# One decoder layer in one kernel: step stores moved to GpSimd's queue, beside a new front, cross maxima, head scratch layout and expert dispatch

## The chip, the cores and the metric

One core of one Trainium2 chip runs the whole program. The metric is device time in microseconds, the median of several executions; lower is better.

## What is computed

The layer is post-norm: self-attention, cross-attention, then a feed-forward of eight experts of which each token takes one.

```python
x = layernorm(x + self_attn(x))                 # x: (2, 1024, 512), 16 query heads, 4 key heads, 32 wide
x = layernorm(x + cross_attn(x, ctx, mask))     # ctx: (2, 2048, 512); score = -1e9 where mask == 1
logits = x @ router_w + router_b                # 8 experts
gate, idx = softmax(logits).max, .argmax
x = layernorm(x + gate * (x @ expert_w[idx] + expert_b[idx]))
```

The mask keeps some 1,500 to 2,048 keys forbidden, so that most groups of 256 keys hold nothing to attend to. The kernel finds for each batch the one group that matters (a general branch handles the rest).

## The kernel before, in words

Work is written out by hand, engine by engine, with semaphores; there is no scheduler. It is cut into units: units 0 to 15 are self-attention (512 queries x 4 heads x 1,024 keys, in eight steps of 128 keys), units 16 to 31 are cross-attention (two steps of 128 keys each). So there are 160 steps, 128 of self and 32 of cross.

A step holds on TensorE four score tiles (L1019, or L1023 with a mask matmul L1025 in cross), four tiles of the maxima pass for a group of tiles 13 steps ahead in self and 3 ahead in cross (`max_tile`: L1000; in cross two L1005 and a mask matmul L1008 that adds the mask times -2^100), the products with the values (L1041), and every second step the sums (L1051). ScalarE does the exponentials (L843), VectorE the maxima (`max_part`: L1291, L1293), GpSimd adds probabilities of two steps (`pair_sum`, L708). `JOB`s fill the gaps at places given by `fillers()`: projections of queries (`Q`), keys (`K`, `CK`) and values, output projections (`WO`, `XWO`, L1128), transposes and router logits (`RO`, L1141). The maxima tiles of cross use two PSUM banks. In units 15 to 31 the inverse of the sums is taken directly (L1381), two of four parts a step.

A Q, K or CK job ends on ScalarE (`high`, L792: the high part) and VectorE (`low`, L1308: the rest), into one of two buffers `hi`/`lo`; `store_head` on SyncE's queue waits for it and stores three parts to DRAM (L361 for Q); `load_queries` (L376) and `load_keys` (L380) fetch them back as 96 rows, head by head. `high` and `low` wait for the stores of two jobs before.

The front, ahead of step 0, has the first jobs and 13 groups of maxima (`FRONT`). GpSimd meanwhile zeroes the expert scratch `xs_sc` (L679). After the last step the jobs in `LAST` finish cross-attention; its rows are normalised by GpSimd (L690). VectorE then works out each token's slot, GpSimd scatters all 16 row tiles to `xs_sc` (L766), SyncE loads tiles of one expert back (L637), TensorE transposes them (L1249) and multiplies by that expert (L1265, L1267), and GpSimd scatters the results to `out` (L772).

Of the kernel before, what the change touches and what calls it, by code (L numbers as in the profile page):

```python
# [5 lines left out]
F32 = mybir.dt.float32  # L6
# [8 lines left out]
ds = bass.ds  # L15
# [11 lines left out]
ZT = -(-XT // 8)  # L27
R = 3 * DH
ROW = D + 4
# [38 lines left out]
def slot(s):  # L68
# [10 lines left out]
FRONT = [("K", 0), ("Q", 0), ("K", 1), ("Q", 1), ("V", 0), ("V", 1), ("Q", 2), ("g", 0), ("g", 1), ("K", 2), ("g", 2), ("g", 3),  # L79
         ("V", 2), ("g", 4), ("g", 5), ("K", 3), ("g", 6), ("g", 7), ("V", 3), ("T", 0), ("g", 8), ("g", 9), ("g", 10), ("g", 11), ("g", 12)]  # L80
# [3 lines left out]
def fillers():  # L84
# [12 lines left out]
    for v in range(3, 16):  # L97
        put(v - 3, 0, 1, ("Q", v))
# [37 lines left out]

def stored(n):

    return 48 * len(range(n % 2, n + 1, 2)) if n >= 0 else 0
# [21 lines left out]
def bank_users():  # L161
# [9 lines left out]
    for g in range(13):  # L171
        for j in range(4):
            tile(4 * g + j, BANK_A + j % 2)
# [12 lines left out]
    return bank, prev, job_after, jobs_done  # L186


MAX_BANK, MAX_PREV, JOB_AFTER, JOBS_DONE = bank_users()
# [8 lines left out]
def decoder_layer(nc, x, xT, ctxT, mask, wqT, bq, wkT, bk, wvT, bv, woT, bo,  # L198
                  xwqT, xbq, xwkT, xbk, xwvT, xbv, xwoT, xbo, rw, rb, ew, eb, out):
    with ExitStack() as ctx:  # L200
# [6 lines left out]
        def dram(name, shape, dt=F32):  # L207
# [4 lines left out]
        q_sc = dram("q_sc", (32 * 4 * R, 512))  # L212
        k_sc = dram("k_sc", (B * HKV * R, S))
# [3 lines left out]
        xs_sc = dram("xs_sc", (8 * ZT * P, ROW))  # L217
# [13 lines left out]
        hi = area[:, 6144:7168].bitcast(F32R).rearrange("p (r t) -> p r t", r=2)  # L231
        lo = area[:, 7168:8192].bitcast(F32R).rearrange("p (r t) -> p r t", r=2)
        probs = [area[:, 8192 + n * 2048:10240 + n * 2048].rearrange("p (h t) -> p h t", h=4) for n in range(3)]
        mb = area[:, 14336:16384]
        kst = sb("kst", [P, 4 * S], F32R)
# [7 lines left out]
        xty = sb("xty", [P, NT, ROW])  # L243
        xt = [xty[:, 4 * t:4 * t + 4, :].rearrange("p i n -> p (i n)")[:, 0:2048].rearrange("p (k t) -> p k t", k=KC) for t in range(4)]
# [10 lines left out]
        zeros = pc[:, 0:ROW]  # L255
# [12 lines left out]
        minus1, eps_s = sb("minus1", [P, 1]), sb("eps_s", [P, 1])  # L268
# [15 lines left out]
        slotf, slot_u = sb("slotf", [P, NT]), sb("slot_u", [P, NT], U32)  # L284
        tile_e, tile_f = sb("tile_e", [1, XT, E]), sb("tile_f", [1, XT])
        tile_i, tile_u = sb("tile_i", [1, XT], I32), sb("tile_u", [1, XT], I32)
        number, steps, iotaT = sb("number", [P, NT], I32), sb("steps", [P, NT]), sb("iotaT", [1, XT])


        xs = [atta[:, n * ROW:(n + 1) * ROW] for n in range(XB)]  # L290
        xsT = atta[:, XB * ROW:XB * ROW + 2 * D].rearrange("p (n k t) -> p n k t", n=2, k=KC)
# [20 lines left out]
            mi_mm mi_free j_hi st0 st1 k_ld0 k_ld1 k_ld2 k_ld3 q_ld0 q_ld1 q_ld2  # L312
            a_mm a_red afin mrow sc exp pv dadd den oev lev
# [4 lines left out]
            f_w0 f_w1 f_w2 f_w3 f_w4 f_w5 f_w6 f_w7 f_l f_ex f_sel f_cum f_slot f_te f_ebz f_ebi f_ebs f_ebd f_zero f_sc  # L318
# [18 lines left out]

        def residual(job):
            return job[1] * 4 + job[2] + (0 if job[0] == "WO" else 16)

        def out_row(r):

            return xres[:, r % 4, :] if r < 16 else xty[:, r - 16, 0:D]

        @block.sync
        def _(sp):
            xT_r = xT.rearrange("(k p) t -> p k t", p=P)
            sp.dma_start(wkv[:, :, 0:P], wkT.rearrange("(k p) n -> p k n", p=P)).then_inc(s["w_k"], 16)
            sp.dma_start(xt[0], xT_r[:, :, 0:512]).then_inc(XTS[0], 16)
            sp.dma_start(wq[:, :, 0:P], wqT[:, 0:P].rearrange("(k p) n -> p k n", p=P)).then_inc(s["w_q0"], 16)  # L350

            def store_head(job):
                kind, a = job
                n = HEADNO[job]
                sp.wait_ge(s["mi_free"], JOB[job] + 1)
                parts = (hi, lo, hi) if kind != "Q" else (hi, hi, lo)
                for c, part in enumerate(parts):
                    src = part[:, n % 2, :].bitcast(F32)
# [9 lines left out]
            def stores_done(job):  # L368
                n = HEADNO[job]
                sp.wait_ge(s[f"st{n % 2}"], stored(n))  # L370
# [1240 lines left out]
```

## Time and profile before

| | |
|---|---|
| median of 3 runs | 1305.95 us (1303.01 to 1307.42) |
| profiled execution, its own time | 1302.8 us |
| its span | 1301.1 us |
| outside the span | 1.7 us |
| TensorE / VectorE / ScalarE / GpSimd busy | 1120.7 / 621.5 / 557.7 / 607.1 us |
| mean granted TensorE clock | 0.919 |

Times are in us from the start of the span. Busy shares are means over stages with different limits: which wait ends last in a stage has to be read there. In a row of a stretch the engines stand in the order PE (TensorE's matmuls), PEld (its weight loads), DVE (VectorE), ACT (ScalarE), POOL (GpSimd).

### The profile page before, as it was taken

What the parts mean: (1) busy time and instruction counts of PE and PEld (TensorE: products, weight loads), DVE (VectorE), ACT (ScalarE), POOL (GpSimd) and SP (SyncE); (2) the same over time, 40 slices, a digit from 0 to 9 for tenths busy, and PEclk for the clock granted to TensorE, in tenths of its full rate; (3) what the DMA queues carried; (4) which work ended last, traced back from release to release, by engine and by line L of the source; (5) the groups of instructions that cost most, each with busy time, mean ns of one, the idle gap of its engine ahead of it and who ended that gap; (6) DMA issues with size and microseconds to landing.
All of it is one profiled execution on the core that took longest, in us unless ns stands there. A gap on an engine that the chain in (4) does not pass through costs nothing.

```text
span 1301.1 us, 15466 instructions
## 1 busy us (share of the span) xinstructions
PE 1120.7 (86%) x5002; PEld 542.0 (42%) x5002; DVE 621.5 (48%) x1094; ACT 557.7 (43%) x1161; POOL 607.1 (47%) x494
## 2 busy tenths in 40 slices
PE   6389999999999989999998988988698898671997
PEld 3245444444434434444644434443344453340443
DVE  0156666664545655445455304553464564231454
ACT  0001787775757545544344564442243453210211
POOL 4000666666635646544396664361535363644122
PEclk9676999999999989999998999989898999575998
DMA  8562433443434321354251332313633221116231
GB/s 319 181 172 93 137 119 108 120 142 107 131 120 154 89 57 36 90 181 136 66 166 34 87 118 61 82 58 103 190 99 98 57 50 34 33 43 234 70 110 65
DMA packets 84484, 141.49 MB, mean 109 GB/s; under 512 B 12499, under 2 KB 25427, under 8 KB 84395
## 3 DMA queue, kind: packets, MB, share of 16 engines
q1 hardware_dynamic: 73644, 116.93, 30.2%
q0 software_dynamic: 4544, 14.77, 3.0%
q10 hardware_dynamic: 6208, 8.72, 2.0%
q8 instruction: 44, 0.72, 0.2%
q14 instruction: 44, 0.35, 0.1%
HBM read 89.43 MB, written 51.74 MB: 109 GB/s over the span
## 4 chain that ended last, share of the span: by engine, by line
PE 63%; DMA 11%; DVE 9%; POOL 7%; issue 4%; ACT 3%; SPq 1%; POOLq 0%; DVEq 0%; ACTq 0%
PE ps L1000 10%; PE ps L1041 9%; PE ps L1096 8%; PE ps L1128 7%; PE ps L1019 7%; PE ps L1265 5%; PE ps L1051 4%; POOL area L708 4%; DMA q_sc<-area 4%; DVE m_part L1291 3%; DMA k_sc<-area 3%; PE ps L1005 2%; DMA qst<-q_sc 2%; PE ps L1008 2%; PE ps L1025 1%
## 5 line engine op out<-in xcount | busy, mean ns | idle before, releaser
L708 POOL TENSOR_TENSOR area<-area 128x512 f32<-128x512 f32 x320 | 398.8, 1278 | 391.9 <-PE ps L1041 391.8
L843 ACT ACTIVATE area<-ps 128x512 f32<-128x512 f32 x640 | 346.0, 599 | 250.0 <-PE ps L1019 152.1
L1291 DVE TENSOR_REDUCE m_part<-ps 128x1 f32<-128x512 f32 x512 | 325.4, 683 | 103.1 <-PE ps L1000 100.9
L1000 PE MATMUL ps<-kst,qst 96*128 96x512 f32 x512 | 249.4, 491 | 50.7 <-DVE m_part L1291 36.4
L1019 PE MATMUL ps<-qst,kst 97*128 97x512 f32 x512 | 189.2, 413 | 1.6 <-ACT area L843 1.4
L1000 PEld LDWEIGHTS ps<-kst,qst 96*128 96x128 f32 x512 | 99.9, 196 | 198.1 <-DVE m_part L1291 106.5
L1041 PE MATMUL ps<-area,vall 128*32 128x512 f32 x1280 | 177.4, 627 | 0.0
L1293 DVE TENSOR_REDUCE m_part<-ps 128x2 f32<-128x512 f32 x128 | 85.7, 682 | 76.1 <-PE ps L1008 76.0
L1019 PEld LDWEIGHTS ps<-qst,kst 97*128 97x128 f32 x512 | 98.1, 193 | 40.8 <-ACT area L843 18.4
L1005 PE MATMUL ps<-kst,qst 96*128 96x256 f32 x256 | 76.6, 383 | 36.3 <-DMA qst<-q_sc 11.5
L702 POOL TENSOR_TENSOR atta<-atta,dn 128x512 f32<-128x512 f32 x17 | 21.6, 1270 | 174.5 <-DVE dn L1381 174.5
L1051 PE MATMUL ps<-area,ones 128*32 128x512 f32 x640 | 86.5, 614 | 0.3 <-POOL area L708 0.3
L1096 PE MATMUL ps<-xty,area 128*128 128x512 f32 x160 | 76.6, 623 | 9.5 <-DMA xty<-xT_dram 8.3
L1023 PE MATMUL ps<-qst,kst 97*128 97x512 f32 x128 | 79.8, 655 | 5.2 <-ACT area L843 5.2
L1005 PEld LDWEIGHTS ps<-kst,qst 96*128 96x128 f32 x256 | 49.6, 209 | 65.5 <-issue 22.8
L1265 PE MATMUL ps<-area,atta 128*128 x160 | 73.9, 605 | 0.0
L1128 PE MATMUL ps<-atta 128*128 128x512 f32 x128 | 62.4, 637 | 8.0 <-POOL atta L702 6.8
L877 ACT ACTIVATE pc<-area,minus 128x256 bf16<-128x256 int32 x128 | 64.3, 515 | 1.0 <-DMA area<-mask_dram 1.0
L1096 PE MATMUL ps<-xty,atta 128*128 128x512 f32 x128 | 60.8, 619 | 1.3 <-DVE area L1308 1.3
L1381 DVE RECIPROCAL dn<-dn 128x128 f32<-128x128 f32 x68 | 59.0, 913 | 0.0
L1128 PE MATMUL ps<-area,atta 128*128 128x512 f32 x128 | 58.1, 596 | 0.6 <-DVEq L1337 0.6
L772 POOL DMA_INDIRECT out_dram<-vall,atta x20 | 19.7, 985 | 82.1 <-DVE vall L1565 82.1
(156 smaller groups left out, 1098.5 us busy)
## 6 DMA issues: line engine op xcount, KB each, us to landing
q_sc<-area SPq DMA_DIRECT2D x96, 256.0 KB
qst<-q_sc SPq DMA_DIRECT2D x32, 768.0 KB, 6.2
area<-mask_dram SPq DMA_DIRECT2D x64, 256.0 KB, 3.8
xs_sc<-pc POOLq DMA_DIRECT2D x8, 774.0 KB, 12.5
atta<-xs_sc SPq DMA_DIRECT2D x20, 258.0 KB, 2.7
xres<-x_dram SPq DMA_DIRECT2D x16, 256.0 KB, 4.7
x_sc<-xres SPq DMA_DIRECT2D x16, 256.0 KB, 2.1
xres<-x_sc SPq DMA_DIRECT2D x16, 256.0 KB, 3.0
```

The costliest lines, as they stand in the source:

```text
L708: nc.gpsimd.tensor_tensor(probs[slot(2 * q)][:, h, :], probs[slot(2 * q)][:, h, :], probs[1][:, h, :], ALU.add).then_inc(s["dadd"], 1)
L843: nc.scalar.activation(probs[slot(n)][:, h, :], ps[:, (4 * n + h) % 3, :], ACT.Exp, scale=SCALE).then_inc(s["exp"], 1)
L1000: last = mm(ps[:, bank, :], qst[0:R, u % 3, h, i * P:(i + 1) * P], kst[0:R, k * S + half * 512:k * S + half * 512 + 512], start=True, stop ...
L1005: mm(ps[:, bank, i * GK:(i + 1) * GK], qst[0:R, u % 3, h, (2 * f + i) * P:(2 * f + i + 1) * P], kst[0:R, k * S + h * GK:k * S + (h + 1) * ...
L1019: mm(ps[:, bank, :], kst[0:R + 1, k * S + c * P:k * S + (c + 1) * P], qst[0:R + 1, u % 3, h, :], start=True, stop=True)\
L1041: last = mm(ps[h * DH:(h + 1) * DH, BANK_O, :], v, probs[slot(n)][:, h, :], start=(c == 0), stop=(c == chunks(u) - 1), skip_group_check=True)
L1051: last = mm(ps[h * DH:(h + 1) * DH, BANK_L, :], ones[:, 0:DH], probs[slot(2 * q)][:, h, :], start=(c == 0), stop=(c == chunks(u) - 2), ski ...
L1096: last = mm(ps[:, bank, :], w[:, k, c0:c0 + P], xt[t][:, k, :], start=(k == 0), stop=(k == KC - 1))
L1128: last = mm(ps[:, bank, :], att[:, (u0 + k) % 8, i * P:(i + 1) * P], (wo if kind == "WO" else wq)[:, k, :], start=(k == 0), stop=(k == KC ...
L1265: mm(ps[:, n % 4, :], xsT[:, n % 2, k, :], area[:, ds(expert * (KC * D) + k * D, D)], start=(k == 0), stop=True, skip_group_check=True)
L1291: nc.vector.reduce_max(m_part[:, n // 2, n % 2:n % 2 + 1], ps[:, bank, :], AX.X).then_inc(s["a_red"], 1)
L1293: nc.vector.reduce_max(m_part[:, 2 * n:2 * n + 2, 0], ps[:, bank, :].rearrange("p (i k) -> p i k", i=2), AX.X).then_inc(s["a_red"], 1)
```

## The change

The stores of the Q and CK jobs of the steps are issued by GpSimd, one step after the job. But the diff holds more:

- the scratch of heads is laid out by part (128 whole rows a store) and loaded with three DMAs of 32 rows; there are eight `hi`/`lo` buffers in the front, two later;
- the front copies the keys of unit 0 and queries of unit 0 from SBUF to SBUF, runs Q3 to Q6 ahead of step 0 (nine fillers `Q` stay in the self steps of units 1 to 9, where 13 were), uses five banks for its maxima, and drops the zeroing; all loads of x go by SyncE;
- the maxima of cross lose the mask matmul; VectorE adds the mask instead, in two instructions a tile;
- the last sums need no pair sum; rows 24 to 31 of cross are normalised by VectorE;
- ScalarE stores the normed rows to `x2_sc`; the slots are inverted with one-hot matmuls and GpSimd gathers each expert's rows from `x2_sc`, in place of scatter and load.

```diff
-FRONT = [("K", 0), ("Q", 0), ("K", 1), ("Q", 1), ("V", 0), ("V", 1), ("Q", 2), ("g", 0), ("g", 1), ("K", 2), ...
+FRONT = [("K", 0), ("Q", 0), ("K", 1), ("V", 0), ("Q", 1), ("g", 0), ("V", 1), ("g", 1), ("Q", 2), ("g", 2), ("K", 2), ("g", 3), ("V", 2),
+         ("g", 4), ("K", 3), ("g", 5), ("V", 3), ("g", 6), ("Q", 3), ("g", 7), ("Q", 4), ("g", 8), ("T", 0), ("g", 9), ("Q", 5), ("g", 10),
+         ("Q", 6), ("g", 11), ("g", 12)]
...
-    for v in range(3, 16):
-        put(v - 3, 0, 1, ("Q", v))
+    for v in range(7, 16):
+        put(v - 6, 0, 1, ("Q", v))
...
+def part_buffer(n):
+    return n if n < 8 else n % 2
...
-            tile(4 * g + j, BANK_A + j % 2)
+            tile(4 * g + j, (4 * g + j) % 5)
...
+        def store_head(eng, job):
+            kind, a = job
+            n = HEADNO[job]
+            eng.wait_ge(s["mi_free"], JOB[job] + 1)
+            hi, lo = part_at[part_buffer(n)]
+            parts = (hi, lo, hi) if kind != "Q" else (hi, hi, lo)
+            for c, part in enumerate(parts):
+                src = part.bitcast(F32)
+                done = s[store_sem(n)]
+                if kind == "Q":
+                    eng.dma_start(q_sc[(3 * a + c) * P:(3 * a + c + 1) * P, :], src).then_inc(done, 16)
...
@@ load_queries
-                sp.dma_start(qst[0:R, v % 3, :, :].bitcast(F32), q_sc[v * 4 * R:(v + 1) * 4 * R, :].rearrange("(h r) t -> r h t", r=R))\
-                  .then_inc(s[f"q_ld{v % 3}"], 16)
+                for c in range(3):
+                    sp.dma_start(qst[c * DH:(c + 1) * DH, v % 3, :, :].bitcast(F32),
+                                 q_sc[(3 * v + c) * P:(3 * v + c + 1) * P, :].rearrange("(h d) t -> d h t", d=DH)).then_inc(s[f"q_ld{v % 3}"], 16)
...
+            def keys_straight(a):
+                sp.wait_ge(s["mi_free"], JOB["K", a] + 1)
+                hi, lo = part_at[part_buffer(HEADNO["K", a])]
+                for c, part in enumerate((hi, lo, hi)):
+                    sp.dma_start(kst32[c * DH:(c + 1) * DH, a * 512:(a + 1) * 512], part[0:DH, :].bitcast(F32)).then_inc(s["k_ld0"], 16)
...
@@ SyncE, in each step
-                    for job in FILL[n, w]:
-                        if job[0] in ("Q", "CK"):
-                            store_head(job)
@@ GpSimd, in each step
+                    for job in FILL[n - 1, w] if n else ():
+                        if job[0] in ("Q", "CK"):
+                            store_head(pool, job)
@@ GpSimd, front
-            for j in range(8):
-                pool.dma_start(xs_sc[j * ZT * P:(j + 1) * ZT * P, :].rearrange("(n p) d -> p n d", p=P),
-                               zeros.rearrange("p (o d) -> p o d", o=1).broadcast_to([P, ZT, ROW])).then_inc(s["f_zero"], 16)
...
@@ GpSimd, tail
-            for i in range(NT):
-                nc.gpsimd.indirect_dma_start(xs_sc, bass.IndirectOffsetOnAxis(ap=slot_u[:, i:i + 1], axis=0), xty[:, i, :], None)\
-                  .then_inc(s["f_sc"], 16)
+            def gather(n):
+                nc.gpsimd.indirect_dma_start(xs[n % XB], None, x2_sc, bass.IndirectOffsetOnAxis(ap=row_u[:, n:n + 1], axis=0))\
+                  .then_inc(s[f"f_xs{n % XB}"], 16)
...
@@ max_tile, cross
-                    last = mm(ps[:, bank, :], neg_ident[:, :], mask0[u // 8 - 2][:, row:row + 2, :].rearrange("p i k -> p (i k)"),
-                              start=False, stop=True, skip_group_check=True)
@@ max_part, cross
-                    nc.vector.reduce_max(m_part[:, 2 * n:2 * n + 2, 0], ps[:, bank, :].rearrange("p (i k) -> p i k", i=2), AX.X).then_inc(s["a_red"], 1)
+                    for i in range(2):
+                        last = nc.vector.tensor_tensor_reduce(out=ps[:, bank, i * GK:(i + 1) * GK], in0=ps[:, bank, i * GK:(i + 1) * GK],
+                                                              in1=mask0[u // 8 - 2][:, u // 4 % 2 * 4 + n % 2 * 2 + i, :], scale=1.0, scalar=LOWEST,
+                                                              op0=ALU.add, op1=ALU.max, accum_out=m_part[:, 2 * n + i, 0:1])
...
@@ VectorE, inverse_spread
+                if r >= 24:
+                    dve.wait_ge(s["o_rs"], r // 2 + 1)
+                    for i in (r - 1, r):
+                        nc.vector.tensor_scalar(out_row(i), out_row(i), mv[:, i % 4, 0:1], rs[:, i % 4:i % 4 + 1], ALU.subtract, ALU.mult)\
+                          .then_inc(s["o_y"], 1)
...
@@ VectorE and TensorE, tail
+            flag(nc.vector.tensor_tensor(past, per_token_n(slotf[:, :], XT + 1), per_tile(iotaX[:, :]).broadcast_to([P, NT, XT + 1]), ALU.is_ge))
+            flag(nc.vector.reduce_sum(tile_1[:, :], past, AX.X))
+            flag(nc.vector.scalar_tensor_tensor(out=place[:, :], in0=tile_1[:, :], scalar=-float(P), in1=slotf[:, :], op0=ALU.mult, op1=ALU.add))
+            flag(nc.vector.tensor_tensor(past[:, :, 0:XT], past[:, :, 0:XT], past[:, :, 1:XT + 1], ALU.subtract))
+            for w, value in enumerate((number, gate)):
+                flag(nc.vector.tensor_tensor(at_tile[:, :, w, :], past[:, :, 0:XT], per_token_n(value[:, :], XT), ALU.mult))
+            for half in range(2):
+                nc.vector.tensor_tensor(at_place[:, rows, :], ...[P, 8, P], per_tile(column)..., ALU.is_equal).then_inc(s["f_at"], 1)
...
+                for i in range(half * 8, half * 8 + 8):
+                    last = mm(ps[:, 6, 0:2 * XT], at_place[:, i, :], at_tile[:, i, :, :].rearrange("p w n -> p (w n)"), start=(i == 0), stop=(i == NT - 1))
```

## Rows read from the trace of the kernel before

**Rows 1.** Stretches: busy us (count) of five engines, clock, DMA share, GB/s:

```profile
0.00:124.90 124.90, 82.56 (x242) 47.44 (x243) 43.98 (x70) 8.01 (x12) 13.41 (x33) 0.78 0.57 189
...
793.00:1131.60 338.60, 289.37 (x1353) 142.34 (x1343) 160.87 (x267) 131.34 (x223) 156.38 (x116) 0.90 0.30 83
```

**Rows 2.** Chain that ended last, front and first self steps: start, us, what:

```profile
19.27 18.59 DMA k_sc<-area
...
40.62 16.32 DMA k_sc<-area
...
57.42 6.34 DMA qst<-q_sc
...
80.63 6.09 PE ps L1092 x32
...
125.70 0.43 PE ps L1019
...
157.49 0.43 PE ps L1000
...
160.79 3.65 PE ps L1096 x8
...
168.67 0.86 PE ps L1051 x8
```

**Rows 3.** Timeline of the front: start, us, engine, line, what:

```profile
8.48 6.34 POOL L679 DMA_DIRECT2D xs_sc<-pc  x8 [0.32 <-POOL two_ones L676]
...
21.57 3.60 PE L1096 MATMUL ps<-xty,atta 128*128 128x512 f32 x8
...
25.00 3.73 PE L1092 MATMUL ps<-area,xty 128*128 128x128 f32 x32
```

**Rows 4.** Groups by line and shape, 793 to 1131: busy us, mean ns | idle:

```profile
L1293 DVE TENSOR_REDUCE m_part<-ps 128x2 f32<-128x512 f32 x117 | 78.2, 681 | 67.1 <-PE ps L1008 67.1
L1381 DVE RECIPROCAL dn<-dn 128x128 f32<-128x128 f32 x62 | 54.0, 914 | 0.0
L1308 DVE SCALAR_TENSOR_TENSOR area<-ps,xbq_s,area 128x512 fp32r<-128x512 f32 x4 | 3.0, 750 | 18.2 <-ACT area L792 18.2
```

**Rows 5.** Chain, one plain cross step:

```profile
810.68 0.44 PE ps L1005 x2
811.12 0.23 PE ps L1008
...
815.64 0.43 PE ps L1005 x2
```

**Rows 6.** DMA issues 883 to 897: GB/s in 40 slices; issues, KB, us to landing:

```profile
GB/s 0 0 0 0 41 29 6 12 12 59 59 59 105 94 117 94 94 117 94 99 111 94 105 105 94 117 94 94 117 94 94 117 94 117 176 146 257 375 404 380
...
q_sc<-area SPq DMA_DIRECT2D x6, 256.0 KB
```

**Rows 7.** Waits of 793 to 1131: us in total, times, longest:

```profile
PEld ps L1005 <- DMA qst<-q_sc: 14.4, 4, 6.1
```

**Rows 8.** Timeline, GpSimd in the self steps:

```profile
176.23 5.01 POOL L708 TENSOR_TENSOR area<-area 128x512 f32<-128x512 f32 x4 [2.36 <-PE ps L1041]
```

**Rows 9.** Groups by line, 1165 to 1301:

```profile
L766 POOL DMA_INDIRECT xs_sc<-xty,slot_u x16 | 15.5, 971 | 15.0 <-DVE slot_u L1541 10.4 <-issue 4.6
L1565 DVE TENSOR_SCALAR vall<-vall,mv,rs 128x512 f32<-128x512 f32 x20 | 11.0, 551 | 0.7
L1540 DVE TENSOR_REDUCE slotf<-lg 128x16 f32<-128x128 f32 x1 | 0.3, 286 | 0.0
```

**Rows 10.** Chain that ended last, in the tail:

```profile
1157.29 4.14 POOL xty L690 x2
...
1173.95 0.30 DVE slotf L1540
...
1200.02 1.97 PE ps L1249 x8
```

**Rows 11.** Page, DMA issues: KB each, us to landing:

```profile
xs_sc<-pc POOLq DMA_DIRECT2D x8, 774.0 KB, 12.5
```

More of the change, by code:

```diff
@@ L134, with store_sem, queries_loaded, keys_loaded @@
 HEADNO = {j: n for n, j in enumerate(HEADS)}
+def part_buffer(n):
+    return n if n < 8 else n % 2
+def store_sem(n):
+    return f"st{part_buffer(n)}" if n < 11 else f"sw{n % 2}"
 def stored(n):
-    return 48 * len(range(n % 2, n + 1, 2)) if n >= 0 else 0
+    jobs = [i for i in range(n + 1) if store_sem(i) == store_sem(n)]
+    return sum(0 if HEADS[i] == ("Q", 0) else 48 for i in jobs)
+def queries_loaded(v):
+    return 48 * (v // 3 + (v % 3 > 0))
+def keys_loaded(k, n):
+    return 48 * n + 48 + (48 if k == 0 else 0)
 def job_bank(m):
@@ L172, in bank_users @@
         for j in range(4):
-            tile(4 * g + j, BANK_A + j % 2)
+            tile(4 * g + j, (4 * g + j) % 5)
+    front = dict(last)
     for n in range(NSTEP):
@@ L834, in exps @@
             def exps(n, heads):
+                if n < 3 and 0 in heads:
+                    if n == 0:
+                        act.wait_ge(s["k_ld0"], 96)
+                    for i in (2 * n + 2, 2 * n + 3):
+                        act.wait_ge(s[f"st{i}"], stored(i))
                 for h in heads:
@@ L960, in _ @@
                     spread(job)
+            for i in range(4):
+                store_row(12 + i)
             act.wait_ge(s["f_l"], 2)
@@ L1048, in sums @@
                     pe.wait_ge(s["lev"], u)
-                pe.wait_ge(s["dadd"], 4 * q + 4)
-                for h in range(4):
-                    last = mm(ps[h * DH:(h + 1) * DH, BANK_L, :], ones[:, 0:DH], probs[slot(2 * q)][:, h, :], start=(c == 0),
-                              stop=(c == chunks(u) - 2), skip_group_check=True)
+                alone = q == NSTEP // 2 - 1
+                if not alone:
+                    pe.wait_ge(s["dadd"], 4 * q + 4)
+                for part in range(2 if alone else 1):
+                    for h in range(4):
+                        last = mm(ps[h * DH:(h + 1) * DH, BANK_L, :], ones[:, 0:DH], probs[slot(2 * q + part)][:, h, :], start=(c == 0 and part == 0),
+                                  stop=(not alone or part == 1), skip_group_check=True)
                 last.then_inc(s["den"], 1)
@@ L1227, in _ @@
                     products(n - 1)
-                if n % 2 and 3 <= n <= NSTEP + 1:
+                if n % 2 and 3 <= n <= NSTEP - 1:
                     sums((n - 3) // 2)
+                if n == NSTEP:
+                    sums(NSTEP // 2 - 1)
                 for job in FILL[n, 1]:
```

281 lines of the change are left out of this document (161 added, 120 removed).

## The prediction

> **What bounds the kernel now.** I read the page first, for the shape of the run: TensorE is busy for 1120.7 of 1301.1 us, and no other engine for half. Then the chain of waits, the timeline and busy time by stretch told which stage is bound by what.
>
> *Front, 0 to 125.7.* TensorE has four fifths of its clock and is busy for two thirds of the time [rows 1]. The chain shows why: the stores of K0, 18.6 us, then those of K1, 16.3 us, then the query load, 6.3 us, so that the first maxima tile starts at 63.8 and step 0's first score at 125.7 [rows 2]. The zeroing of the expert scratch (eight DMAs issued from 8.5 on) lies beside those stores [rows 3].
>
> *Self, to 793.* TensorE follows TensorE in the chain. A plain step takes 3.30 us (157.49 to 160.79); one with a Q job takes 7.88 us (160.79 to 168.67) [rows 2].
>
> *Cross, 793 to 1132.* TensorE is busy for 289 of 339 us at 0.90 of its clock, VectorE for 161 [rows 1]. A plain step is 4.96 us of matmuls back to back, of which each of four mask matmuls L1008 is 0.23 [rows 5]. TensorE also waited some 14 us for query loads [rows 7].
>
> *Tail.* From the slots (1174.25) to the load of the first expert tile (1200.02) it is a chain of 16 scatters [rows 10].
>
> **The change part by part.** Named for its stores, its weight lies elsewhere.
>
> *Front, -38.* K0, Q0 and K1 stay where they are. In place of stores and loads K1 needs high and low (0.70 and 0.75), three issues (0.67 each) and a landing of 2 to 3.5 us. K1's matmuls end at 21.57 [rows 3], so its keys are there at about 28.5. V0 (3.73) and Q1 (3.43, the spacing 21.57 to 25.00) fill just that time [rows 3], so maxima begin at 28.7 instead of 63.8. What is left ahead of step 0: seven Q/K jobs x 3.43 = 24.0, three V x 3.73 = 11.2, 13 groups at some 1.15 (0.44 for the first tile and 0.23 for three, as the step's tiles) = 15.0, together 50.2. VectorE needs 52 tiles x 0.70, plus jobs: 45, less than TensorE, but the last two groups follow Q6 and cost 5.6 on VectorE. That gives step 0 at about 84. I add 4 for hand-overs: 88, against 125.7: -38. Bounds: 84 (-42), and all jobs at the cold price (a V took 6.09 at half clock, ratio 1.6 [rows 2]): 28.7 + 71 = 100 (-26).
>
> *Four Q jobs fewer in self, -17.5.* 7.88 - 3.5 = 4.4 each, x 4. They are paid for in the front.
>
> *Stores from GpSimd, +3.* Twenty-five Q and four CK jobs, three DMAs each: 87 issues. GpSimd issued 258 KB scatters at 0.97 each [rows 9], and the zeroing at 6.34/8 = 0.79 [rows 3], so 2.4 to 2.9 us a job. Behind them wait the pair sums of the same step, and for those TensorE's sums and ScalarE's exponentials two steps on. GpSimd idles 2.4 us after each burst of 5.0 [rows 8], and a step with a job is 4.4 longer: 6.8 covers 2.9. Where jobs come four steps in a row, norms and biases lie there too. I take +3; bounds 0 and 10.
>
> *Store layout, in the -13 below.* Six stores, 1.5 MB, run at about 100 GB/s on a plateau, while loads right behind them reach 375 to 404 [rows 6]. With whole rows of 128 partitions I expect some 300. The Trainium skill (DMA: Bandwidth & Descriptors, Why a DMA increments its semaphore by 16 and not by 1) says that the engines used are the largest number up to 16 that divides both slowest dimensions: 4 for a target of (4, 32, 512), 16 for (128, 512). The plateau at a quarter of the later rate agrees.
>
> *Cross, -21.* (a) The mask matmul goes. In the 18 steps with jobs TensorE is the bound: 4 x 0.23 = 0.92 x 18 = -17. (b) VectorE: a 512-wide reduction is 681 ns and a 128-wide one 286 [rows 4, 9], so a 256-wide one is about 418; with a second operand from SBUF +67 (750 against 683) [rows 4]: 485, twice a tile = 0.97 against 0.68. A plain step with inverses then costs VectorE 4 x 0.97 + 2 x 0.91 + 0.1 = 5.8, more than TensorE's new 4.5 and more than the 5.4 of today with sums: +0.45 x 11 steps = +5. So the removed matmuls give nothing in plain steps. (c) Waits for query loads, 14.4 [rows 7], which two pairs of slow stores cause in the main: -13. (d) The row of maxima comes later against a shorter step, +4. Sum -21. Bounds: VectorE never the bound and all waits gone, -32 - 14 = -46; the two instructions as dear as the whole 512-wide one (0.75 each), VectorE then needs 4 x 1.5 + 1.9 = 7.9 a step: +30 in place of +5, so +4.
>
> *Tail, -20.5.* Norms of the last four rows: 4.14 becomes 2 x 0.55 [rows 9, 10], -3. The same for rows 24 to 27, where TensorE waited for GpSimd: -4. Routing: six operations of some 380 elements (0.55), one small (0.2), the first of two of 1,024 (1.2 each) make 5.9 with hand-overs, then eight matmuls of the second half 2.4, index 0.3, gather issue 1.3, landing 2.7: from 1174.3 to 1186.9, against 1200.0: -13. First gather instead of sixteenth scatter is the point. Expert loads move up, since GpSimd clears the bias rows earlier. Later gathers cost GpSimd 2 x 0.97 + waits per tile of 4.45: hidden. -0.5 for the last sums. Bounds -15 and -26.
>
> **Sum.** -38 - 17.5 + 3 - 21 - 20.5 = -94. The profiled execution took 1302.8: 1208.8. The median of the runs is 3.15 higher: **1212 us**, about -7%.
>
> **Rivals.**
> *VectorE is the bound of cross.* The nearest row of a two-operand instruction is 750 ns for twice the width; if half the width saves little (fixed cost, accumulator), cross gives +4 instead of -21: 1237. For: VectorE's work rises most exactly where two banks leave no slack. Against: 512 to 128 elements shrinks a reduction from 681 to 286 [rows 4, 9].
> *VectorE stays hidden.* -46 in cross: 1187. For: half of VectorE's time was idle there [rows 1]. Against: the sum per plain step.
> *GpSimd becomes the bound.* All 87 issues on the path: 84 us, 1293; half of them, 1251. Against: its idle 2.4 us after each burst [rows 8].
> *Slower than before: late stores stop the ring.* Twenty jobs come in consecutive steps with two buffers, so a buffer is wanted again some 15.8 us (two steps of 7.9) after its job. Store time is a burst ahead (5.0), issue (2.9) and landing L. The 774 KB DMAs from GpSimd's queue landed after 12.5 [rows 11], which makes 20.4, a stall of 4.6 x 20 = 92: 1304, no change. It is slower from L = 12.8 on. Against: those eight were 6.2 MB at once; stores of 768 KB a job are an eighth. The Trainium skill (SBUF — State Buffer, SBUF: two separate sides) warns that a DMA of GpSimd's queue waits for its descriptors while VectorE runs a two-port operation, 3.1 us instead of 0.62; an estimate by that page is 7.5 us more a job. No row here shows such a delay, and VectorE mostly reads PSUM; I count it with GpSimd as the bound.
> *The front stays slow.* Keys or x arrive late and TensorE stays cold: step 0 at 100, 1224.
>
> **How the numbers follow.** Forecast (1197 to 1227, the slow front within it) 0.64; VectorE bound 0.14; VectorE hidden and a faster front 0.13; GpSimd bound 0.06; the ring 0.03, of which slower 0.02. An interval from the hidden case with some spare (1180) to the bound one (1238) leaves about 0.2 out. A difference under 0.3% (4 us) can't be told from none: faster 0.97, same 0.01, slower 0.02.
>
> **What would show it.** After: first maxima tile at 28 to 31, first score of a step at 84 to 100; no self step with a Q job ahead of unit 1; two instructions of about 0.49 us on VectorE per cross tile, and their finish as what TensorE's L1005 waits for in plain steps; no waits for query loads in cross above 3 us; stores at 300 GB/s; matmuls of the first expert tile at 13 us after the slots. GpSimd's direct DMAs at 0.8 to 1.0 us each. I am wrong if those cost more than 2 us, if the straight copies take over 10 us, if the new instruction takes over 0.65, or if TensorE's granted clock in cross falls below 0.90.

## The result, and the profile after

The changed kernel takes 1198.33 us (1196.61 to 1201.43, 4 runs) where the kernel before takes 1304.48 in the same session: a ratio of 0.919, interval 0.916 to 0.922. The profiled execution spans 1198.0 us, 103 less. Forecast were 1212 us, with 1180 to 1238 as the range. Of the 13.7 us between forecast and median, 9 are terms of the sum; the other 4.6 lie in the step from the profiled execution to the median, which I took as +3.15 from the kernel before and which came out as -1.4.

To compare stages I cut each span at the exponentials of the steps: the end of step 0's (front), of step 127's (self), of step 159's (cross), and the rest (tail). The table is worked out from the traces of all kernels of this study; the experiments below refer to it.

```
us in               front   self  cross   tail   span
before              126.8  666.7  320.6  187.0  1301.1
changed              85.4  642.9  300.6  169.0  1198.0
changed, again       86.3  642.1  299.9  169.0  1197.4
stores_sync          86.4  642.8  289.3  169.5  1188.1
own_step             85.3  645.0  292.5  169.9  1192.8
mask_tensor          84.7  646.5  308.3  172.3  1211.8
norm_gpsimd          86.7  642.6  303.1  175.2  1207.5
keys_scratch         91.8  645.0  296.6  169.0  1202.5
front_masks          85.7  645.7  299.4  169.0  1199.9
sync_front           85.8  642.4  292.6  169.5  1190.4
old_layout          126.9  672.4  316.9  170.0  1286.3
before_layout       112.1  656.0  303.3  183.3  1254.6
before_zero_late    117.0  687.5  325.1  187.2  1316.8
before_both         102.9  663.8  300.6  185.0  1252.3
```

So the change gave -41 in the front, -24 in self, -20 in cross and -18 in the tail.

The busy time by stretch (columns as in [rows 1]) shows the front, the cross steps, and the gap between the last normed row and the first expert tile:

```profile
0.00:87.10 87.10, 74.32 (x279) 45.08 (x280) 46.11 (x76) 12.90 (x22) 11.30 (x33) 0.95 0.79 249
...
728.40:1028.90 300.50, 250.92 (x1150) 124.12 (x1163) 177.81 (x612) 125.55 (x215) 149.64 (x120) 0.90 0.34 97
...
1074.00:1097.50 23.50, 9.40 (x40) 8.55 (x40) 12.09 (x37) 0.26 (x1) 3.95 (x4) 0.50 0.10 25
```

TensorE is now busy for 85% of the front at 0.95 of its clock (66% at 0.78 in [rows 1]), and the DMA engines move 249 GB/s there, not 189. In cross both its busy time (-38) and the span are less; VectorE's grew by 17. The clock in cross is the same 0.90.

The chain that ended last, in the front; it answers to [rows 2]:

```profile
28.41 0.92 PE ps L1078 x4
...
67.39 8.68 DMA q_sc<-area
...
77.63 4.78 DVE m_part L1378 x8
...
86.29 0.80 PE ps L1078
87.08 0.43 PE ps L1096
```

The first maxima tile starts at 28.41 (forecast 28 to 31, before 63.8). The first score that stands in this chain is at 87.08 (forecast 88, before 125.70); some of step 0's lie just ahead of it in both kernels, which is why its exponentials are over at 85.4. From the first maxima tile to 63.8 TensorE runs through; behind it one landing of a store, 8.68 us, is left in the chain.

Page rows of the new store (columns as in [rows 4] and [rows 6]):

```profile
L398 POOL DMA_DIRECT2D q_sc<-area x75 | 40.9, 550 | 46.9 <-DVE area L1404 46.9
...
q_sc<-area POOLq DMA_DIRECT2D x75, 256.0 KB, 2.8
```

A store costs GpSimd 0.55 us, not 0.8 to 0.97, and lands after 2.8.

Groups by shape of the cross steps, 728 to 1029:

```profile
L1383 DVE CUSTOM_DVE_ANT_0 ps<-ps,area 128x256 f32<-128x256 f32 x232 | 91.0, 453 | 31.7 <-PE ps L1083 31.5
...
L1383 DVE DVE_READ_ACCUMULATOR2_ANT m_part<- 128x1 f32 x233 | 32.8, 141 | 0.0
```

The new instruction is 453 ns, and each is followed by one of 141 that reads the accumulator: 0.594 a group of keys, 1.19 a tile where 0.97 was forecast.

Waits of the same stretch (us in total, times, longest), which answer to [rows 7]:

```profile
PE ps L1083 <- DVE m_part L1383: 15.0, 9, 2.4
ACT area L860 <- DMA q_sc<-area: 11.1, 1, 11.1
```

Of TensorE's waits for query loads one of 4.2 us is left, where the longest was 6.1; I had written that none would be above 3. TensorE's maxima wait for VectorE as forecast, 9 times, 15.0 us. ScalarE's `high` waits once, for 11.1 us, for the stores of an earlier job. The kernel before has the same total in two waits, the longer 6.6: what is new is that it stands at one place.

Timeline of the tail, from the last two normed rows to the first expert tile; it answers to [rows 9, 10]:

```profile
1065.62 1.00 DVE L1449 TENSOR_SCALAR xty<-xty,mv,rs 128x512 f32<-128x512 f32 x2
...
1068.82 3.42 PE L1221 MATMUL ps<-rw_s,vall 128*128 128x8 f32 x16
1069.07 2.57 ACTq L871 DMA_DIRECT2D x_sc<-xty  x4
...
1080.33 0.28 DVE L1641 TENSOR_REDUCE slotf<-lg 128x16 f32<-128x128 f32 x1
...
1083.77 2.36 DVE L1655 TENSOR_TENSOR xres<-place,pc 128x1024 f32<-128x1024 f32 x2
...
1085.05 7.06 PE L1337 MATMUL ps<-dn,xres 128*128 128x46 f32 x32 [8.72 <-DVE xres L1655]
...
1092.62 1.09 POOL L826 DMA_INDIRECT atta<-x_sc,row_u  x1 [41.65 <-DVE gate_x L1667]
...
1097.52 1.11 PE L1331 MATMUL ps<-ident,atta 128*128 128x128 f32 x4 [0.31 <-DMA atta<-x_sc,row_u]
```

The norms of two rows take 1.00 where GpSimd took 4.14. From the end of the slots (1080.61) to the transposes that the chain goes through (1097.52) are 16.9 us; before it was 25.8 (1174.25 to 1200.02). Forecast were 12.6. The matmuls that invert the slots take 7.06 from first to last, in the stretch whose clock is 0.50 in the table above.

### The profile page after: what moved, and what is told of

The parts are those of the page before. It is cut to its first block, busy times and chain, and to the rows that moved or that the text cites. A ratio compares the mean times of both kernels' runs of the same rounds, so it can differ in the third digit from the quotient of the medians.

```text
span 1198.0 us, 15733 instructions
## 1 busy us (share of the span) xinstructions
PE 1069.5 (89%) x4893; PEld 524.1 (44%) x4914; DVE 647.2 (54%) x1496; ACT 557.2 (47%) x1162; POOL 639.6 (53%) x574
## 4 chain that ended last, share of the span: by engine, by line
PE 69%; DVE 11%; POOL 7%; issue 6%; DMA 3%; ACT 3%; SPq 0%; POOLq 0%; ACTq 0%; DVEq 0%
PE ps L1078 10%; PE ps L1118 10%; PE ps L1176 10%; PE ps L1208 8%; PE ps L1096 8%; PE ps L1352 6%; POOL area L766 5%; PE ps L1131 5%; DVE m_part L1378 2%; DVE dn L1482 2%; PE ps L1083 2%; DVE ps L1383 2%; DMA q_sc<-area 1%; ACT area L860 1%; PE ps L1100 1%
## 5 line engine op out<-in xcount | busy, mean ns | idle before, releaser
L766 POOL TENSOR_TENSOR area<-area 128x512 f32<-128x512 f32 x316 | 394.5, 1279 | 239.0 <-PE ps L1118 237.6
L1078 PE MATMUL ps<-kst,qst 96*128 96x512 f32 x512 | 236.3, 473 | 28.7 <-DVE m_part L1378 28.4
L1096 PE MATMUL ps<-qst,kst 97*128 97x512 f32 x512 | 187.8, 410 | 1.9 <-ACT area L922 1.4
L1383 DVE CUSTOM_DVE_ANT_0 ps<-ps,area 128x256 f32<-128x256 f32 x256 | 100.3, 454 | 37.9 <-PE ps L1083 37.7
L1083 PE MATMUL ps<-kst,qst 96*128 96x256 f32 x256 | 77.8, 388 | 30.0 <-DVE m_part L1383 15.7
L760 POOL TENSOR_TENSOR atta<-atta,dn 128x512 f32<-128x512 f32 x17 | 21.7, 1274 | 149.2 <-DVE dn L1482 149.2
L1176 PE MATMUL ps<-xty,area 128*128 128x512 f32 x160 | 76.7, 624 | 16.4 <-DMA xty<-xT_dram 8.1
L1208 PE MATMUL ps<-atta 128*128 128x512 f32 x128 | 63.8, 649 | 8.8 <-POOL atta L760 6.8
L398 POOL DMA_DIRECT2D q_sc<-area x75 | 40.9, 550 | 46.9 <-DVE area L1404 46.9
L1100 PE MATMUL ps<-qst,kst 97*128 97x512 f32 x128 | 58.8, 492 | 5.2 <-ACT area L922 5.2
L1208 PE MATMUL ps<-area,atta 128*128 128x512 f32 x128 | 61.6, 626 | 1.5 <-DVEq L1433 1.3
```

What stands on the lines that cost most here:

```text
L766: nc.gpsimd.tensor_tensor(probs[slot(2 * q)][:, h, :], probs[slot(2 * q)][:, h, :], probs[1][:, h, :], ALU.add).then_inc(s["dadd"], 1)
L1078: last = mm(ps[:, bank, :], qst[0:R, u % 3, h, i * P:(i + 1) * P], kst[0:R, k * S + half * 512:k * S + half * 512 + 512], start=True, stop ...
L1083: last = mm(ps[:, bank, i * GK:(i + 1) * GK], qst[0:R, u % 3, h, (2 * f + i) * P:(2 * f + i + 1) * P], kst[0:R, k * S + h * GK:k * S + (h ...
L1096: mm(ps[:, bank, :], kst[0:R + 1, k * S + c * P:k * S + (c + 1) * P], qst[0:R + 1, u % 3, h, :], start=True, stop=True)\
L1176: last = mm(ps[:, bank, :], w[:, k, c0:c0 + P], xt[t][:, k, :], start=(k == 0), stop=(k == KC - 1))
L1208: last = mm(ps[:, bank, :], att[:, (u0 + k) % 8, i * P:(i + 1) * P], (wo if kind == "WO" else wq)[:, k, :], start=(k == 0), stop=(k == KC ...
```

## Experiments

Each kernel ran five rounds against the kernel before. Ratios are to that kernel in the same session.

**The changed kernel again**, the reference of the first seven.

> The changed kernel once more, as the yardstick of this chip: about 1198, and 0.919 of the kernel before.

1201.22 us, ratio 0.923 (0.920 to 0.926). The stages repeat within 1 us. The longest step now is step 138, at 23.7 us.

**stores_sync: the change that the title names, undone.** SyncE issues the step stores, in the job's own step; all else stays.

```diff
@@ GpSimd, in each step
-                    for job in FILL[n - 1, w] if n else ():
-                        if job[0] in ("Q", "CK"):
-                            store_head(pool, job)
@@ SyncE, in each step
+                    for job in FILL[n, w]:
+                        if job[0] in ("Q", "CK"):
+                            store_head(sp, job)
```

> The step stores alone go back to SyncE's queue, in the step of their job. Theory 1 (which queue issues them does not lie on the path; the layout and the rest of the diff carry the gain): within 4 us of the changed kernel, 1194 to 1202, and GpSimd's pair sums start up to 1.7 us earlier in a step with a job at no gain. Theory 2 (SyncE stands waiting for the low half and the loads queued behind it come late; that is where some 9 us of self-attention beyond the forecast came from): 1205 or more, with waits for query or residual loads back. Theory 3 (GpSimd's issues cost, as in the steps 108 and 109 that came out longer than before): 1193 or less.

1190.41 us, ratio 0.914 (0.911 to 0.917): about 11 us faster than the changed kernel. The number is that of theory 3, but not its place: step 108 differs by 0.5 us and step 109 not at all. Self is the same to 1 us; the 10.6 us are in cross, 9.7 of them at steps 138 to 140. The chain of the changed kernel (again) at that place:

```profile
826.54 1.08 POOL q_sc L398 x2
827.62 2.93 DMA q_sc<-area
...
830.63 0.70 ACT area L860
```

And GpSimd's timeline there:

```profile
820.38 1.26 POOL L760 TENSOR_TENSOR atta<-atta,dn 128x512 f32<-128x512 f32 x1 [18.03 <-DVE dn L1482]
821.60 4.94 POOL L766 TENSOR_TENSOR area<-area 128x512 f32<-128x512 f32 x4
826.48 3.27 POOL L398 DMA_DIRECT2D q_sc<-area  x6
```

GpSimd stands for 18.0 us at the scaling L760, which waits for VectorE's inverses; behind it in the same queue are four pair sums, and behind these the stores of two jobs, six issues in a row. A third job's `high` needs a buffer of the first and waits until 830.63. SyncE had issued the same six stores from 813.63 on:

```profile
813.63 6.79 SPq L398 DMA_DIRECT2D q_sc<-area  x6
```

**own_step: is it the engine or the place?** GpSimd issues the stores, but in cross in the job's own step, ahead of the scaling and the pair sums.

```diff
-                    for job in FILL[n - 1, w] if n else ():
+                    for job in FILL[n, w] if NSELF <= n else ():
+                        if job[0] in ("Q", "CK"):
+                            store_head(pool, job)
+                    for job in FILL[n - 1, w] if 0 < n <= NSELF else ():
```

> As the changed kernel, but in the cross steps GpSimd issues the stores in the step of their job, ahead of the wait for the inverse sums and of the pair sums. If what the queue change cost is that Q28's and Q29's stores stand behind these on GpSimd (issued at 826.5 where SyncE issued them at 813.6), the 8 us come back with the queue left as it is: 1190 to 1194, step 138 at 15 to 17 us in place of 23.7. Rival: GpSimd's queue itself is slower for these stores (generation, landing): no more than 2 us come back, 1198 to 1201.

1190.32 us, ratio 0.913 (0.910 to 0.916), level with stores_sync; step 138 takes 15.7. GpSimd's timeline:

```profile
820.73 1.60 POOL L398 DMA_DIRECT2D q_sc<-area  x3 [3.80 <-DVE area L1407]
822.35 1.28 POOL L760 TENSOR_TENSOR atta<-atta,dn 128x512 f32<-128x512 f32 x1
```

Each job's stores leave as soon as its low part is there. So GpSimd's queue as such costs nothing here; a place behind a long wait in it costs 11 us. These two are the fastest kernels measured here.

**mask_tensor: the mask matmul back on TensorE**, one 512-wide reduction a tile on VectorE.

```diff
-                        last = mm(ps[:, bank, i * GK:(i + 1) * GK], ...)
+                        mm(ps[:, bank, i * GK:(i + 1) * GK], ...)
+                    last = mm(ps[:, bank, :], identb[:, :], mask0[u // 8 - 2][:, row:row + 2, :]..., start=False, stop=True)
@@ VectorE
-                    for i in range(2):
-                        last = nc.vector.tensor_tensor_reduce(...)
+                    nc.vector.reduce_max(m_part[:, 2 * n:2 * n + 2, 0], ps[:, bank, :].rearrange("p (i k) -> p i k", i=2), AX.X)
```

> The mask of the cross maxima goes back to TensorE (128 matmuls), the two VectorE instructions a tile become one reduction again. My forecast had -17 in steps with jobs, +5 in plain ones and +4 from later maxima, so undoing it should cost 8 (1206). Rival: VectorE's pair is 1.19 us a tile on the trace where I took 0.97, and plain cross steps wait for it; then undoing it costs nothing or gains (1192 to 1199).

1210.69 us, ratio 0.929 (0.926 to 0.932): the mask on VectorE is worth about 9 us by the medians, 8 by the ratios; by the table +8.4 in cross. Waits for the maxima in this kernel's cross steps:

```profile
PE ps L1085 <- DVE m_part L1385: 9.4, 6, 1.7
```

On TensorE's matmuls they are 9.4 us against the 15.0 of the changed kernel: the 5.6 are what the longer VectorE work costs TensorE in waits, and less than what the removed matmuls give.

**norm_gpsimd: rows 24 to 31 normed by GpSimd again.**

```diff
@@ VectorE, inverse_spread
-                if r >= 24:
-                    dve.wait_ge(s["o_rs"], r // 2 + 1)
-                    for i in (r - 1, r): nc.vector.tensor_scalar(out_row(i), ...)
@@ GpSimd, norm
-                if r >= 24:
-                    return
```

> As the changed kernel, but rows 24 to 31 are normalised by GpSimd again (2.07 us a row where VectorE takes 0.50). My forecast had -3 for the last four rows and -4 for rows 24 to 27; so undoing it costs 7: 1206 to 1209. Rival: TensorE has other jobs beside rows 24 to 27, and only the last pair counts: 3, 1203 to 1205.

1209.57 us, ratio 0.927 (0.924 to 0.931): worth 8 by the medians, 6 by the ratios. In the traces 6.2 lie in the tail and 3.7 in step 159 (9.07 us here, 5.33 in the changed kernel). The timeline shows the last pair of rows, 4.13 us for 1.00:

```profile
1072.36 4.13 POOL L746 TENSOR_SCALAR xty<-xty,mv,rs 128x512 f32<-128x512 f32 x2 [2.73 <-DVE rs L1445]
```

**keys_scratch: unit 0's keys through DRAM scratch** (stores of K0 and K1, load), in place of the straight copies.

```diff
-            keys_straight(0)
+            store_head(sp, ("K", 0))
...
-            keys_straight(1)
+            store_head(sp, ("K", 1))
+            stores_done(("K", 0)); stores_done(("K", 1))
+            load_keys(0, 0)
```

> Unit 0's keys go through DRAM scratch again, with the new layout and no zeroing beside them; queries stay straight. If the copy inside SBUF is what saved the front: six stores and three loads take some 6 + 5 us, first maxima tile at 35 to 38 in place of 28.4 and first score 7 to 9 later, 1206. Rival: TensorE has projections to do meanwhile and the front has slack at Q6, which waits for its buffer: first score within 3 us of 87, and 1200.

1201.85 us, ratio 0.922 (0.919 to 0.926): no difference from the changed kernel in the medians, 5.5 to 6.4 us in the front of the traces. The chain shows why so little is lost:

```profile
24.62 4.32 DMA k_sc<-area
...
29.85 2.61 DMA kst<-k_sc
...
32.60 2.04 PE ps L1077 x4
```

The way over DRAM takes 7 us of landings where it took 18.6, 16.3 and 6.3 in [rows 2]. The first maxima tile starts at 32.6: of the way from 63.8 to 28.4 the straight copies made the last 4.2 us.

**front_masks, sync_front: the last landing in the front.** SyncE issues the stores of Q3 and Q4 ahead of four mask loads; the second kernel has this and stores_sync.

```diff
-            for n in range(4):
-                load_mask(n)
-            for job in (("Q", 3), ("Q", 4), ("Q", 5), ("Q", 6)):
-                store_head(sp, job)
+            for job in (("Q", 3), ("Q", 4)):
+                store_head(sp, job)
+            for n in range(4):
+                load_mask(n)
+            for job in (("Q", 5), ("Q", 6)):
+                store_head(sp, job)
```

> As the changed kernel, but SyncE stores Q3 and Q4 ahead of the four mask loads in the front. In the changed kernel Q6 waits for the store of Q4, which lands 8.7 us after its issue, behind 1 MB of masks. If that wait is on the path, ScalarE's high part of Q6 moves from 76.2 to 70 or less and the first score from 87 to about 81: 1192 to 1196. Rival: the last eight maxima tiles on VectorE and late masks for ScalarE take it back: 1199 to 1202.

> Both: step stores on SyncE's queue and Q3, Q4 stored ahead of the masks. If the two gains lie in different stages they add up: 1201 - 11 - 6 = 1184. If one hides the other: 1188 to 1190.

1200.9 us, ratio 0.921 (0.917 to 0.925), and 1193.11, ratio 0.915 (0.912 to 0.918): no gain in either. In front_masks the landing has gone from the chain, and VectorE's maxima stand in its place:

```profile
64.51 1.89 DVE m_part L1380 x3
...
77.94 4.78 DVE m_part L1380 x8
```

The front is over at 85.7, not sooner than without this edit (85.4, 86.3): TensorE reaches Q6's matmuls through 1.89 us of maxima, and the eight maxima of the last groups, 4.78 us, stand at its end in both.

**before_layout: the store layout alone, in the kernel before.** Nothing else of the change.

```diff
-                        sp.dma_start(q_sc[a * 4 * R:(a + 1) * 4 * R, :].rearrange("(h c d) t -> c h d t", c=3, d=DH)[c], src)
+                        sp.dma_start(q_sc[(3 * a + c) * P:(3 * a + c + 1) * P, :], src)
@@ load_queries (load_keys likewise)
-                sp.dma_start(qst[0:R, v % 3, :, :].bitcast(F32), q_sc[v * 4 * R:(v + 1) * 4 * R, :].rearrange("(h r) t -> r h t", r=R))
+                for c in range(3):
+                    sp.dma_start(qst[c * DH:(c + 1) * DH, v % 3, :, :].bitcast(F32),
+                                 q_sc[(3 * v + c) * P:(3 * v + c + 1) * P, :].rearrange("(h d) t -> d h t", d=DH))
```

> The kernel before with only the scratch layout changed (a store writes 128 whole rows, a load is three DMAs of 32 partitions). If the four-dimensional target held a store to a quarter of the engines: stores run at some 300 GB/s in place of 100, K0's and K1's chain entries of 18.6 and 16.3 us shrink, the double query stores of cross no longer delay loads: -20 to -30, 1275 to 1283. Rival: the zeroing (6.2 MB issued at 8.5 us) made the front's stores slow; then the front stays within 5 us and only cross gains: 1290 to 1296.

1257.56 us, ratio 0.967 (0.965 to 0.969): -43 us, more than I expected even now. By the table it is -15 in the front, -11 in self, -17 in cross and -4 in the tail. The edit changes the loads too, from one DMA to three: a query load of 768 KB landed after 6.2 us in the kernel before, and its three parts of 256 KB land after 4.3. What of the 43 us is theirs was not separated. The landings in its front's chain:

```profile
19.13 9.90 DMA k_sc<-area
31.48 6.04 DMA k_sc<-area
```

and the DMA engines in 40 slices of 856 to 870, which holds the same six stores as [rows 6]. The first line is the busy share of the 16 engines in tenths, the second the rate:

```profile
DMA  0000299999601000000069999999899999999999
GB/s 0 0 0 0 105 374 369 398 369 380 234 12 53 0 0 0 0 0 0 0 252 404 357 404 375 287 193 199 328 304 228 234 211 217 246 231 205 249 243 208
```

The busy shares of the kernel before in the slices of [rows 6]:

```profile
DMA  0000141202212232232222222322322323966999
```

Stores run at 370 to 400 GB/s with nine tenths of the engines' time busy, where the plateau in [rows 6] is at 100 GB/s with two to three tenths. So the old stores kept about a quarter of the 16 engines busy, and the new ones all of them.

**before_zero_late, before_both: is the zeroing what slows the stores of the front?** The eight zeroing DMAs leave the front for step 8; the second kernel has the layout as well.

```diff
-            for j in range(8):
-                pool.dma_start(xs_sc[j * ZT * P:(j + 1) * ZT * P, :]..., zeros...)
...
@@ GpSimd, in the steps
+                if n == 8:
+                    for j in range(8):
+                        pool.dma_start(xs_sc[j * ZT * P:(j + 1) * ZT * P, :]..., zeros...)
```

> The kernel before with only the zeroing of the expert scratch moved from 8.5 us into self-attention (step 8). If the zeroing made the front's stores slow: first maxima tile at 45 in place of 63.8, 1284. If the layout did: front within 5 us of before, 1298 to 1304.

> Both. Stores and loads of K0 and K1 then take some 5 + 3 us as in the changed kernel with keys through scratch, first maxima tile at about 36 and the front some 25 shorter: 1272 to 1278. If each of the two alone is enough, this is no better than the better of them.

1310.73 us (1303.91 to 1318.52), ratio 1.007 (1.003 to 1.010), slower by 0.7%; and 1257.14, ratio 0.967 (0.965 to 0.970), the same as the layout alone, where I expected 1272 to 1278. Each front is 9 to 10 us shorter, so the zeroing did cost there, but self pays it back. The trace of before_zero_late is of its longest execution, so its row in the table is some 8 us longer than its median. In before_zero_late the chain has

```profile
18.57 10.17 DMA k_sc<-area
...
31.48 16.41 DMA k_sc<-area
...
169.94 13.48 DMA den_sc<-dn
```

K0's stores land in 10.2 and not in 18.6, K1's still take 16.4; and a store of 8 KB (the sums) waits 13.5 us beside the moved zeroing, in step 14, which takes 21.0 us where it was 3.9. Dropping the zeroing, as the changed kernel can, is worth something; these kernels don't show how much.

**old_layout: the layout alone undone, in the changed kernel.** Stores go head by head, four times 32 rows, 96 apart; the counts of DMAs are those of the changed kernel.

```diff
-                    eng.dma_start(q_sc[(3 * a + c) * P:(3 * a + c + 1) * P, :], src).then_inc(done, 16)
+                    eng.dma_start(q_sc[a * 4 * R:(a + 1) * 4 * R, :].rearrange("(h c d) t -> c h d t", c=3, d=DH)[c], src).then_inc(done, 16)
```

> The changed kernel with the scratch of heads laid out head by head again, as it was before (each store goes to 4 x 32 rows of 512, 96 rows apart); loads stay three DMAs, GpSimd still issues the stores. Theory A, the layout alone is worth some 43 us and the rest adds to it: 1235 to 1250 (ratio 0.95 to 0.96), stores landing in 5 to 6 us instead of 2.8 in self, in the front 10 to 18 us for unit 1's queries and the keys of units 4 to 12, the first score of a step 10 to 15 later, the cross steps with a job in row 10 to 20 longer in all. Theory B, in the changed kernel the layout no longer matters, since the front's straight copies and the eight buffers take it off the path: within 5 us of the changed kernel's 1198 to 1201. Theory C, the rival of the ring (late stores hold the two buffers): with some 100 GB/s a job's 768 KB takes 7.7 us and 2 us of issue, so that jobs in consecutive steps of 7 to 8 us stall one another in both stages: 1260 or more.

1287.68 us (1287.12 to 1290.02), ratio 0.989 (0.986 to 0.993). That is 86 to 89 us slower than the changed kernel (1201.22 and 1198.33) and only 14 faster than before: of the 106 us, all but 14 need the layout. It is theory C's 1260 or more. By the table +41.5 in the front, +29.5 in self, +16.3 in cross. The front's chain:

```profile
27.79 0.92 PE ps L1078 x4
...
40.09 2.52 SPq L398
42.65 13.22 DMA q_sc<-area
...
102.37 15.21 DMA q_sc<-area
```

The first maxima tile still comes at 27.8, yet the first score in the chain stands at 128.6: what the early start gave is lost again at the query stores, which hold up the ring of buffers. In self the stores stand in the chain too, now from GpSimd's queue:

```profile
373.14 1.33 POOL q_sc L398 x2
374.48 14.31 DMA q_sc<-area
```

That step takes 15.15 us (7.17 in the changed kernel), and two more like it 12.21 and 13.42 (7.17 and 5.91). From GpSimd's queue the old layout differs in another way as well. The page rows of that queue, first of the changed kernel, then of old_layout (packets, MB, share):

```profile
q0 software_dynamic: 10448, 32.84, 7.8%
q0 software_dynamic: 24848, 32.96, 10.7%
```

The same bytes take 2.4 times as many packets there. The kernel before had its stores on SyncE's queue, so the two old layouts are not quite the same case, and old_layout with the stores on SyncE was not run.

## Why the prediction came out, and where its steps missed

*Front, -38: near in size (-38.6 by the score in the chain, -41.4 by step 0's exponentials), its cause misplaced.* I gave the gain to the copies from SBUF to SBUF, which skip stores and loads. keys_scratch: they are worth 5.5 to 6.4 us in the front of the traces, nothing in the medians. old_layout: without the new layout the whole new front gives nothing, 126.9 against 126.8, and before_layout: the layout without the new front gives 15 of the 41. Both are needed. My estimate of 28.7 for the maxima and of 84 to 88 for step 0 assumed silently that none of the query stores ahead of it would hold up a buffer, and that holds only at the new landing times. The sum of the work after 28 was near, 58.7 us (28.4 to 87.1) for 55.8 and 4 of hand-overs, but not by its parts: a group of maxima takes TensorE 0.93 us and not 1.15, the last part on VectorE is 4.78 and 2.49 us in the chain for 5.6, and a landing of 8.68 us stands there that I had not counted. front_masks shows that VectorE is next when the last landing goes.

*Four Q jobs fewer, -17.5: about -15.* Steps that lost one went from 8.61 to 4.85, 7.30 to 3.56, 10.97 to 7.16 and 10.74 to 6.71: 3.7 to 4.0 each.

*Self as a whole, -14.5 forecast, -23.8 measured.* This is a term that I left out: waits for stores in self. I read in the chain that "TensorE follows TensorE" and looked at plain steps and steps with one job only. The chain of the kernel before holds store landings in self, of which the two longest are

```profile
372.06 12.71 DMA q_sc<-area
...
742.53 11.13 DMA q_sc<-area
```

Three steps of self before were longer for a store (8.86, 7.34 and 7.70 us, which became 7.17, 3.94 and 5.91), and before_layout alone takes 10.7 off this stage.

*Store layout, "in the -13 below": the step that failed most.* The rate was told too low (370 to 400 GB/s, 300 forecast), and it was priced only where I had seen TensorE wait, for query loads in cross. Its size is 43 us in the kernel before and 86 to 89 in the changed one, there with the stores on GpSimd's queue. The wait of TensorE for a query load is the end of a line of waits; the landings in [rows 2] are three DMAs of 256 KB in 18.6 and in 16.3 us, 42 and 48 GB/s, and stood there to be read beside the plateau of [rows 6]. The Trainium skill's rule (DMA: Bandwidth & Descriptors, Why a DMA increments its semaphore by 16 and not by 1), 4 engines for the old target and 16 for the new, fits both plateaus: a quarter of 400 is 100, and the engines' busy share is two to three tenths against nine.

*Stores from GpSimd, +3: +11, and not where I sought it.* Each issue is 0.55 us, less than forecast, and self does not feel them (642.1 against 642.8). I looked for the time of the issues and for what waits behind them; the cost is in what they wait behind: GpSimd's scaling waits 18 us for inverses, the six stores of two jobs stand in its queue behind that, and the third job finds no buffer. It is the rival of the ring, at one place and by the order of a queue rather than by late landings. I set its price with L = 12.5, a row of 774 KB DMAs, against 2.8 measured. With the old layout it is real in both stages: 14.3 us of landing in self, 11.9 in cross, and 1287.7 us for the 1304 that I gave it. The Trainium skill's warning (SBUF — State Buffer, SBUF: two separate sides), descriptors of GpSimd's queue held up by VectorE, would have made a job of three stores 7.5 us later by my estimate; the median landing of 2.8 us shows nothing of it.

*Cross, -21: -20.1, in part from other terms.* The mask on VectorE, with the later maxima (d), was to give -17 + 5 + 4 = -8 and gives -8.4 (mask_tensor); how the three share it was not measured. Its instruction is dearer than thought, since the accumulator is read out by one of its own, 0.594 us in all. VectorE was therefore closer to being the bound than I put it, but TensorE's waits for it are only 15.0 us against 9.4 with the mask on TensorE; the rival "VectorE is the bound", which needed +30 there, fell. Waits for loads and stores were to give -13; before_layout gives -17. Step 159 gained 3.3 from rows 24 and 25 on, which I had put in the tail. Queue order took 11 back. The four add up to -8.4 - 17.3 - 3.3 + 10.6 = -18.4 for a measured -20; the -17.3 is from the kernel before, where old_layout has 16.3 in the changed one.

*Tail, -20.5: -17.9, or -21 with step 159.* norm_gpsimd gives 6 to 8 for a forecast of -7, but not all of it is the norms. The matmuls right behind step 159 are the same in both kernels, but for eight more in the changed one (its last sums), and run at different clocks (columns as in [rows 1]; first the kernel before, then the changed one):

```profile
1114.10:1131.60 17.50, 15.40 (x76) 8.66 (x68) 2.34 (x7) 4.82 (x7) 9.52 (x7) 0.60 0.19 61
1028.90:1041.00 12.10, 9.75 (x80) 5.87 (x72) 2.34 (x7) 4.87 (x8) 5.50 (x5) 1.00 0.47 162
```

These 5.4 us go with the granted clock: eight products with the values take 1.94 us there before and 1.06 after. From there to the end of the last norms it is 29.8 us before and 25.6 after, -4.2 for the -3 of the last four rows. In norm_gpsimd the same two stretches take 15.2 (at 0.83) and 28.9, so that 3.1 of its 6.2 us in the tail are clock. I had no term for it, and 0.5 for the last sums. Why the clock is lower there in one kernel than in the other was not tested. Routing: 25.8 became 16.9, -8.9 for a forecast of -13. The mis-sized term is the matmuls: I counted eight of the second half, 2.4 us, as if the first half's were done by then. VectorE makes both halves in 2.36 us, and all 32 take 7.06 us at a clock of 0.50, in a stretch in which TensorE is busy for 9.4 of 23.5 us. A gather is 1.09 to issue and lands 3.47 after the second one's issue (1.3 and 2.7 forecast). The slots' last operation starts 13.7 us after the last norms' end and not 12.5: +1.2 that I had no term for. It lies ahead of the last sixteen matmuls of the logits. The same row of the kernel before:

```profile
1162.44 3.42 PE L1141 MATMUL ps<-rw_s,vall 128*128 128x8 f32 x16
```

They start 1.0 us after the last norm there (1161.43) and 2.2 after it in the changed kernel (1066.62, 1068.82), where two rows are normed at once and TensorE has the transposes of both still to do; from their start to that of the slots' last operation it is 11.51 us in both. ScalarE's four stores, 2.57 us ahead of the table load for the router's exponentials, are not the cause: the table is loaded at 1072.94, before its input is ready (1073.09). Behind the first tile the expert part is the same (100.5 against 101.1).

*Sum.* The -94 was 9 short of the -103 in the traces: 9.3 were missing in self and 3.4 in the front, and cross and tail had 3.5 too much. That cross came out within 1 us is luck: what the layout and step 159 gave beyond their terms was cancelled by the 10.6 of the queue's order. That the front came out near is luck in part too, since its gain hung on landings that I had not priced, and so is the tail, where 5.4 us of clock stand in for what routing did not give.

*Open.* The layout gives 43 alone and the rest 14, 57 in sum, and 102 to 106 together. What of the difference belongs to the front's buffers, its order or the dropped zeroing was not separated. Nor is it known how many of the landings in old_layout are late by rate, how many by the DMAs ahead of them, and how many by the packets of GpSimd's queue; so the 14 may be larger with the old stores on SyncE. The expert dispatch was not undone in a run: its 8.9 us are read from the two traces.

## What to carry to other kernels

Before pricing where a store is issued, price the store: divide its bytes by its landing time, and when that is far below what other DMAs reach in the same trace, look at the shape of its DRAM side; a change of layout may be worth more than every reordering, and it is what lets the reordering pay. When an instruction moves to another in-order queue, read what stands ahead of it there and how long that waits, at each place where several come in a row, not only what it adds for those behind. Effects that meet at one ring of buffers don't add: here 14 and 43 alone, 102 to 106 together, so each is worth undoing in the final kernel as well as doing in the first.

## What the runs showed of the hardware

A 256 KB store to 128 whole rows ran at 370 to 400 GB/s with nine tenths of the 16 DMA engines' time busy; to four times 32 rows, at about 100 GB/s with two to three tenths. With the old target DMAs also cost more to issue: on GpSimd 0.55 us a store with the new layout and 0.70 with the old, where the median landing is 6.6 and not 2.8. On SyncE single issues reached 2.52 us in old_layout's front, where they are 0.44 to 0.49 ahead of the landing in the changed kernel's. A two-operand reduction with an accumulator is two instructions on VectorE, 453 and 141 ns at 128 x 256. A small store can be very late beside a bulk transfer: 8 KB landed after 13.5 us. The same matmuls took 12.1 us at a granted clock of 1.00 and 17.5 at 0.60.
